# Gathering expert results in two halves, the second added by the DMA

**Trace summary.** One profiled execution on the slowest core, in us unless ns is written; L12 is line 12 of the kernel. 1 busy time (PEld: TensorE's weight loads), 2 busy tenths in 40 slices (PEclk: granted clock), 3 DMA queues, 4 the chain that ended last, 5 costly groups with the idle time before them and its releaser, 6 DMA issues.

```text
span 523.2 us, 7964 instructions
## 1 busy us (share of the span) xinstructions
PE 360.8 (69%) x2626; PEld 233.5 (45%) x2634; DVE 242.5 (46%) x616; ACT 161.6 (31%) x405; POOL 175.3 (34%) x213
## 2 busy tenths in 40 slices
PE   4994475830000078888799989888888889678685
PEld 2553343310000023453453778666766677555332
DVE  6776567410000046777764533533424444412993
ACT  1440021500000023356367323432324322224352
POOL 5753000377777600000000154353453545332100
PEclk9996556765555557899799989898999999977899
DMA  6266160932223200000002888676677776414931
GB/s 197 81 201 202 49 195 3 312 139 107 107 107 112 101 1 1 3 3 1 3 1 61 266 277 241 206 256 180 204 232 220 243 243 185 128 58 181 373 112 61
DMA packets 38681, 73.91 MB, mean 141 GB/s; under 512 B 6870, under 2 KB 25577, under 8 KB 37616
## 3 DMA queue, kind: packets, MB, share of 16 engines
q1 hardware_dynamic: 29968, 47.28, 29.6%
q0 software_dynamic: 8112, 25.71, 13.1%
q10 hardware_dynamic: 560, 0.41, 0.2%
HBM read 50.41 MB, written 25.05 MB: 144 GB/s over the span
## 4 chain that ended last, share of the span: by engine, by line
PE 50%; another core or an unknown queue 20%; DVE 18%; issue 4%; DMA 4%; ACT 3%; SPq 1%; POOL 1%; ACTq 0%; DVEq 0%; POOLq 0%
PE ps L1147 14%; PE ps L992 8%; PE ps L1061 5%; PE ps L1156 5%; DVE mx L1442 4%; PE ps L1032 3%; DVE mx_low L1442 3%; PE ps L1035 2%; DVE work L1586 2%; PE ps L918 2%; PE ps L1163 2%; DVE work L1513 2%; PE ps L927 1%; PE ps L1006 1%
## 5 line engine op out<-in xcount | busy, mean ns | idle before, releaser
L732 POOL DMA_INDIRECT rank_results<-work,dst x81 | 79.8, 985 | 213.0 <-ACT work L843 160.2
L811 ACT ACTIVATE probs<-ps 128x512 f32<-128x512 f32 (+3 forms) x192 | 83.1, 489 | 193.4 <-PE ps L1045 93.6
L992 PE MATMUL ps<-kz,qz 64*128 64x512 f32 (+3 forms) x192 | 53.4, 515 | 102.8 <-DVE mx L1442 58.6
L1442 DVE TENSOR_REDUCE mx<-ps 128x1 f32<-128x512 f32 (+3 forms) x96 | 54.1, 598 | 108.5 <-remote 84.2
L992 PEld LDWEIGHTS ps<-kz,qz 64*128 64x128 f32 x192 | 24.3, 228 | 136.8 <-issue 105.3
L727 POOL DMA_INDIRECT expert_rows<-rows,slot_i x64 | 61.9, 967 | 19.7 <-issue 19.0
L1513 DVE SCALAR_TENSOR_TENSOR work<-work,ps 96x160 f32<-96x160 f32 x64 | 20.2, 315 | 92.8 <-ACT work L822 47.2
L1032 PE MATMUL ps<-qz,kz 64*128 64x512 f32 (+3 forms) x192 | 46.3, 471 | 10.8 <-DMA negs<-neg_lo 8.1
L1442 DVE TENSOR_REDUCE mx_low<-ps 128x1 f32<-128x512 f32 x64 | 41.7, 685 | 19.5 <-PE ps L992 19.3
L1061 PE MATMUL ps<-probs,v_aug 128*20 128x512 f32 (+3 forms) x384 | 46.0, 556 | 4.8 <-ACT probs L811 4.6
L822 ACT ACTIVATE work<-ps 96x160 f32<-96x160 f32 x64 | 17.4, 298 | 89.0 <-PE ps L1147 65.5
(11 more groups left out here) (195 smaller groups left out, 489.9 us busy)
## 6 DMA issues: line engine op xcount, KB each, us to landing
work<-rank_results POOLq DMA_DIRECT2D x8, 1024.0 KB, 7.4
gate_up_first<-w_gu SPq DMA_DIRECT2D x8, 768.0 KB
probs<-w_gu SPq DMA_DIRECT2D x8, 768.0 KB
rows<-expert_rows SPq DMA_DIRECT2D x32, 136.0 KB
probs<-expert_rows SPq DMA_DIRECT2D x32, 136.0 KB
qz<-qk_parts SPq DMA_DIRECT2D x16, 256.0 KB, 3.9
rows<-w_down SPq DMA_DIRECT2D x8, 384.0 KB
probs<-w_down SPq DMA_DIRECT2D x8, 384.0 KB
```

The source lines that it names most:

```text
L732: pool.indirect_dma_start(yd[:, :], bass.IndirectOffsetOnAxis(ap=at, axis=0), source, None, bounds_check=N * K - 1, oob_is_err=False).then ...
L811: act.activation(probs[:, turn % 4, j, here], ps[:, B_BANKS[n % len(B_BANKS)], here], ACT.Exp, scale=DK ** -0.5).then_inc(s_be, 1)
L992: last = pe.matmul(bank[:, a * width:(a + 1) * width], head_tile(qz, g, j, i), kz[g][head_rows(j), lo // HALF, j // 2, 0:width], start=(a ...
L1442: dve.tensor_reduce(best, bank, AX.X, ALU.max).then_inc(s_ad, 1)
```

**Starting point.**

| | before |
|---|---|
| median of 3 runs | 522.14 us (520.32 to 525.29) |
| profiled execution | 524.89 us, span 523.2 us |
| PE, matmuls | 360.8 us busy, 69% |
| VectorE (DVE) | 242.5 us, 46% |
| ScalarE (ACT) | 161.6 us, 31% |
| GpSimd (POOL) | 175.3 us, 34% |
| gathers `work<-rank_results` | 8 of 1024 KB, median 7.4 us from issue to landing |

**Task.**

```python
xn = _layernorm(x)                                  # x: 1024 tokens x 256
# the mixture of experts, K = 8, E = 64, I = 96
scores = softmax(xn @ gate_weight.T)
topk_w, topk_idx = top_k(scores, K)                 # 8 experts a token
topk_w = topk_w / sum(topk_w)
g = ragged_dot(sorted_tokens, w_gate, group_sizes)
u = ragged_dot(sorted_tokens, w_up, group_sizes)
out = ragged_dot(silu(g) * u, w_down, group_sizes)
outs = out[inv].reshape(-1, K, 256)
y = sum(outs * topk_w[:, :, None], axis=1)          # 8 rows of 256 a token
x = x + attention(xn) + y
```

**Patch.** There are now eight buffers, one for each token tile, each of 4 ranks in place of 8. GpSimd issues eight gathers of ranks 0 to 3 (512 KB each), then, as each has landed, a second gather of ranks 4 to 7 into the same buffer, with which the DMA adds to what lies there. VectorE waits for both, and sums 4 ranks in two adds.

```diff
-GBUFS = 4
+HALF_RANKS = K // 2
...
-        gathered = [work[:, b * K * D:(b + 1) * K * D].rearrange("p (k d) -> p k d", d=D) for b in range(GBUFS)]
+        gathered = [work[:, t * HALF_RANKS * D:(t + 1) * HALF_RANKS * D].rearrange("p (k d) -> p k d", d=D) for t in range(NT)]
...
+            def ranks_of(t, half):
+                return yd[t * P * K:(t + 1) * P * K, :].rearrange("(p a k) d -> p a k d", a=2, k=HALF_RANKS)[:, half]
+
             for t in range(NT):
-                if t >= GBUFS:
-                    pool.wait_ge(s_sum, t - GBUFS + 1)
-                pool.dma_start(gathered[t % GBUFS],
-                               yd[t * P * K:(t + 1) * P * K, :].rearrange("(p k) d -> p k d", k=K),
-                               ).then_inc(s_g[t % GBUFS], 16)
+                pool.dma_start(gathered[t], ranks_of(t, 0)).then_inc(s_g[t], 16)
+            for t in range(NT):
+                pool.wait_ge(s_g[t], 16)
+                pool.dma_start(gathered[t], ranks_of(t, 1), accum_op=ALU.add).then_inc(s_g[t], 16)
...
-                dve.wait_ge(s_g[t % GBUFS], 16 * (t // GBUFS + 1))
-                ranks = gathered[t % GBUFS]
-                for half in (K // 2, K // 4):
-                    link(dve.tensor_tensor(ranks[:, 0:half, :], ranks[:, 0:half, :], ranks[:, half:2 * half, :], ALU.add))
+                dve.wait_ge(s_g[t], 32)
+                ranks = gathered[t]
+                half = HALF_RANKS // 2
+                link(dve.tensor_tensor(ranks[:, 0:half, :], ranks[:, 0:half, :], ranks[:, half:2 * half, :], ALU.add))
                 dve.tensor_tensor(y_sum, ranks[:, 0, :], ranks[:, 1, :], ALU.add).then_inc(s_sum, 1)
```

More of the change, by code:

```diff
@@ L409, in build @@
         s_sdst = sem("spill_addressed")
-        s_g = [sem(f"results_gathered{b}") for b in range(GBUFS)]
+        s_g = [sem(f"results_gathered{t}") for t in range(NT)]
         s_sum = sem("ranks_summed")
```

**After the run.** Change in run time: +2.6%.

| | before | after |
|---|---|---|
| median of 10 runs | 524.86 us (514.15 to 527.15) | 532.26 us (528.31 to 537.35) |
| profiled execution, span | 524.89 us, span 523.2 us | 527.93 us, span 526.2 us |
| VectorE busy | 242.5 us | 233.2 us |
| TensorE matmuls busy | 360.8 us | 359.7 us |
| GpSimd busy | 175.3 us | 182.2 us |

The change makes the kernel slower: ratio 1.0256, 95% interval 1.0182 to 1.033. The ratio leaves disturbed executions out, so it is larger than the ratio of the two medians, 1.014, and the profiled execution of before is one of the slower ones of its kernel (524.89 us, where the fastest took 514.15).

The account below looks back on a forecast made before the run. The prediction took VectorE to bound the kernel where the change acts. From 522.1 us it added 6.5 for the later row copy and took off 2 for the remaining adds: about 527 us, range 520 to 539.

Parts of the forecast that it names:

- VectorE bounds the stage: From first combined token tile to end of the eighth, VectorE was taken as busy in almost all of every stretch.
- the 9.9 forecast: VectorE work taken out of the combines: one add of 1.24 us in each of 8 tiles, 9.9 us.
- the sum: Forecast of the kernel's end: 522.1 + 6.5 for the later row copy - 2 given back = about 527 us.
- 2.5 + 2 = 4.5: VectorE's relief: 2.5 us for two adds before the row copy ends, about 2 us for the six after it.
- The first accumulating half queues behind 4.2 MB of first halves: At the gathers: eight first halves go ahead, so the first combine starts at 490.3 to 491.5, 9 to 10 us late.
- 2.7 + 9.9 = 12.6 us: First halves through at 476.4 + 2.7 + 9.9 = 489.0: 2.7 us start-up, then 4.2 MB at 423 GB/s.
- the half-rate estimate of 2.5: First accumulating 0.5 MB gather: estimated at 2.5 us where the destination is read too, against 1.2 at the plain rate.
- the second case: Accumulating gather whose destination has to be read too: 2.5 us for 0.5 MB in place of 1.2.
- The row copy is 6 to 7 us late: VectorE's copy of the attention rows ends at 496 to 497 in place of 489.8; TensorE waits 6 to 7 us longer.
- The 5.7 us forecast: From first combine to end of VectorE's row copy: 8.2 us before, 5.7 without two adds.
- The six other adds give back about 2 us: After the row copy TensorE is mostly busy, so the six remaining adds, 7.4 us, give back only about 2 us.
- The way to the other side: Strongest counter-case: accumulate at plain rate, rest follows VectorE's chain alone, 9 us late and 9.9 shorter, ending near 521 us.

**Why the direction was right and the loss was underestimated.**

**The main cause.** The change makes the kernel slower because the first token tile is complete 16.9 us after the first gather is issued, in place of 5.2 us, while VectorE and then TensorE wait for it. That such a wait goes through to the end is shown by the old kernel with its first four gathers issued in the order 3, 2, 1, 0: without any split or accumulate its first combine started 12.8 us after the first issue, its end came 55.6 us after it in place of 46.8, and its ratio was 1.0127 (1.0014 to 1.0240). The changed kernel ended at 56.6 us, with a measured ratio of 1.0256 (1.0182 to 1.033). The greatest part of the lateness is the split of the gather itself: with only three first halves ahead and no add in the DMA the first combine still started at 11.8 us, as the next table shows.

**What the wait is made of.** Five profiles, each one step from the next, split the 9.8 us in the end; each is a single execution, counted in us after the first gather's issue.

| step | first combine starts | end | difference in the end |
|---|---|---|---|
| kernel before | 5.2 | 46.8 | |
| first add left out, whole gathers | 5.3 | 41.3 | -5.5 |
| gathers in two dependent halves, three first halves ahead, no add in the DMA | 11.8 | 49.6 | +8.3 |
| all eight first halves ahead | 15.5 | 53.4 | +3.8 |
| the second halves accumulate (the changed kernel) | 16.9 | 56.6 | +3.2 |

So the VectorE work saved was worth 5.5 us, and three things together cost 15.3: the split into two dependent halves, the five more first halves ahead of the first second half, and the accumulate's lower rate. Taken in the other order the last two come out nearly the same: with three first halves ahead and the accumulate kept, the first combine started at 11.7 us and the end came at 52.6, so that the order is worth 3.9 us and the accumulate 3.0.

**Point by point.**

- *VectorE bounds the stage, and one add of 1.24 us a tile goes.* Right: VectorE's busy time fell by 9.3 us of the 9.9 forecast. That not all of it can be had was right too, though more than was allowed for: with the first add left out and nothing else changed, the end came 5.5 us nearer, where the sum had 2.5 + 2 = 4.5. VectorE did not bound the stage to its end either: in the kernel before the chain of waits passes from VectorE to TensorE at 504.6 us, behind the sixth of the eight combines.
- *The first accumulating half queues behind 4.2 MB of first halves, so the first combine is 9 to 10 us late.* The queue does make it late, but by 11.7 us. The mis-sized term is the 2.7 + 9.9 = 12.6 us in which the first halves were to be through. In the trace the last one was issued at 473.4 and landed 10.5 us later, 14.3 us after the first issue: from 474 to 478 us the DMA moved 340 GB/s with its engines fully busy, and only from 478 to 482 us 414, where the sum had 423 from the end of the start-up on. The first accumulating half was complete 2.6 us after that, within 0.1 us of the half-rate estimate of 2.5. That a second half waits for its first one to land had no term in the sum; behind eight first halves it did not need one, as the DMA never ran dry.
- *The accumulate takes 1.2 us at the plain rate or 2.5 us if the destination is read too.* The time of the second case holds: the DMA moved 210 to 212 GB/s during accumulates and 410 during the same transfers without the add, at a busy share of 1.03 to 1.07. The Trainium skill, Collectives: The Full Stack, section "The bandwidth ceiling: the fold count and why AG ≠ RS ≠ AR", says of ring collectives that the reducing step is half as fast as the copying one because its add needs two source reads; this trace agrees in the ratio, 211 to 410, though no run here shows the reads themselves.
- *The row copy is 6 to 7 us late.* It was 9.2 us late. The 5.7 us forecast lay between first combine and copy, so this is the error of the start alone.
- *The six other adds give back about 2 us.* This step failed: from the end of the row copy to the end of the kernel it took 34.0 us, against 33.4 before. TensorE had stopped for 12.4 us, and its granted clock was 0.50 (1.2 GHz) until 498 and below 1.00 until about 502. With zeros multiplied through most of that stop the stretch took 31.6 us, so about 2.4 us had been lost to the clock, by one execution of each kernel; that is about what was to be given back. The stop was in the sum; the clock behind it was not. The Trainium skill, TensorE: Matmul & The Clock Gate, section "What's actually happening", describes a gate with these two levels that depends on how busy TensorE has lately been; the trace agrees, 0.50 behind the stop and 1.00 from 502 us.
- *The way to the other side: VectorE's chain is 9 us late and 9.9 us shorter, so nothing is lost.* It did not happen. Behind the third combine VectorE waited for TensorE's results again and again (0.8 to 1.7 us each), and nearly all of the chain of waits from 492 to 515 us is TensorE's, so the shorter VectorE chain no longer set the end.

In numbers: with the row copy 9.2 us late in place of 6.5, and 0.6 us lost behind it in place of 2 given back, the sum comes to 9.8 us in place of 4.5. That a split gather without an add in a good order still ends 8.3 us behind the whole one was not foreseen. There the second half, issued 4.8 us after the first one, took 7.1 us to land: the DMA had nearly run dry (90 GB/s from 472 to 473 us) and then moved only 229 to 266 GB/s for three microseconds. Why it was so slow stays open, and so does how much of the 8.3 us is the second trip and how much the smaller transfers, as two halves gathered without waiting for each other were not run.

**What to carry to other kernels.**

When several transfers share a queue, ask when the first consumer's last byte lands, not how long the queue is as a whole: a change that leaves the bytes alike but makes the first tile the ninth transfer moves everything that waits for it. A transfer that may only be issued when another has landed makes a second trip, here 4.8 and then 7.1 us where a whole gather took 5.3, and an accumulating one moved half the bytes a second here. So work taken off VectorE in this way has to be hidden behind other work, above all for the first tile. Where a longer wait stops TensorE, look at the granted clock behind the stop and put its cost into the sum; here it was about 2.4 us.

**What the runs showed of the hardware that was not expected.**

- An accumulating gather from DRAM into SBUF moved 210 to 212 GB/s, a plain one in its place 410, with the DMA engines about equally busy (shares of 1.06 to 1.07 and 1.03).
- GpSimd took 0.86 us, by the profile, to issue an accumulating gather of 512 KB and 0.53 us to issue a plain one of the same shape.
- A stop of TensorE of 12.4 us was followed by granted clocks of 0.50, 0.50 and 0.61 in the three rows of 4 us up to 502 us, though TensorE was busy in nearly all of the last two. A stop of 2.5 us behind the matmuls of zeros was followed by one row of 0.57.
- Eight plain gathers of 512 KB were through 14.3 us after the first issue; with the 2.7 us of start-up and the 423 GB/s read from the gathers of 1 MB it would have been 12.6.
- What the add in the DMA cost at the end hardly hung on the order of the halves: 3.2 us with all eight first halves ahead, 3.0 us with three.
